# A token-routed experts stage whose weights go through DRAM instead of TensorE, and one convolved chunk instead of two

## The chip, the cores and the metric

One core of one Trainium2 chip runs the whole program. Its engines work side by side and meet through semaphores: TensorE (PE), VectorE (DVE), ScalarE (ACT), GpSimd (POOL) and SyncE (SP), which only issues DMAs here. The metric is the device time of one execution in microseconds. The kernel before takes 200.36 us, the median of 3 runs (200.31 to 200.74).

## The reference, cut to what matters

The input is 1024 tokens (16 sequences of 64) of 128 values, with a context of 1024 tokens of 96. Four blocks follow one another, each added to the tokens with a gate:

```
x = x + tanh(g_xattn[0]) * xattn0(ctx, layernorm(x), mask)   # 2 heads, normalised q and k, keys from ctx and x
x = x + tanh(g_ffn[0])   * ffn0(layernorm(x))                # the feed-forward
x = x + tanh(g_xattn[1]) * xattn1(layernorm(x), ctx)         # 16 heads of 64
x = x + tanh(g_ffn[1])   * experts(layernorm(x))             # 8 experts, top 2, and a shared one

ffn0:     h = silu(depthwise_conv3(bit_linear(x, w1)) + b);  bit_linear(h, w2)    # 512 hidden channels
          bit_linear rounds each token to 8 bits and the weights to -1, 0, 1
experts:  scores = sigmoid(x @ gate.T);  the 2 best of scores + bias are taken
          routed = x * score;  out += (silu(routed @ w1[e].T) * (routed @ w3[e].T)) @ w2[e].T * score
          shared = silu(x @ sw1.T) * (x @ sw3.T) @ sw2.T
```

## The kernel before, in words

The tokens are 8 tiles of 128, in two halves `g` of 4 tiles (512 tokens). Most work is done for one half at a time, with the channels on the partitions and the 512 tokens along the free dimension, so that a matmul fills one PSUM bank of 512 f32. All matrices but a few are f32; such a matmul is two instructions in the trace.

The order of all work is written out in four strings at the top of the file, one for each of PE, ACT, DVE and POOL, and PE_BANKS gives each PE step its bank or banks. A step is a name and indices: `h0.0.2` is the up-projection of the feed-forward, half 0, chunk 2. Each engine goes through its list in order; a step waits for the semaphore of the steps that it needs, and a PE step also until its bank has been read by whatever empties it (the table EMPTIED). Each engine's queue is thus in order, and the strings say what stands behind a waiting step. SP has its own order of DMAs in the code.

The steps that matter here, in the order of the program:

- `kT1`, `v1`: the second attention's keys and values, 16 + 16 steps of one 512-column matmul each. They need only the context, so they are used to fill PE's time in the first attention and the feed-forward.
- The feed-forward: `xqT` transposes the quantised tokens, `h0.g.c` makes chunk c of 4 (128 channels). The depthwise convolution over 3 neighbouring tokens is done in one of two ways. For a chunk in CONV, PE does it: the ternary weights are multiplied by the three taps (`wtap`, POOL), and `h0` is three matmuls, over all tokens and over tokens shifted to either side (504 columns); `silu0` (ACT) then reads the bank. For the others `h0` is one matmul, `yb` (ACT) scales the bank twice, for the middle tap and the left one, `conv` (DVE) adds the right one, `tap` (POOL) the left one, and `silu0` reads that sum. `zT` transposes the result for the maximum of each token (`amc`, `am2`, DVE), `s2b` spreads the scale, `zq` (DVE) rounds, `f0` is the down-projection, `x2` the new tokens. `stats.2`, `xb.1`, `rstd.2` and `xnorm.2` normalise them, `xT1` transposes, and `qT1.g.c` are the queries' 8 steps.
- The second attention: for each tile `S1` (64 short matmuls), `max1`, `sub1`, `exp1`, `sum1`, `rcp1`, `norm1` (POOL), `P1T`, `pv1` (64 short matmuls), `y1` (8 matmuls), `x3`, `stats3`.
- The experts: `xT3` transposes the normalised tokens, `gate` is the gating matmul, `gsig` the tanh, and `router` (DVE) a chain of small steps that ranks the 8 scores of each token and gives a weight for each expert, zero where it isn't taken. The weight is then split into three bf16 parts (`cs`), `cwT` transposes them to 24 rows, `cwT_out` copies them, and `cwb.g.e` is a bf16 matmul of a selection matrix `sel` with those rows, which puts expert e's weight for each of the 512 tokens on all partitions. `xs` (DVE) multiplies the tokens by the bank once for G and once more for U (`xs2`), since the weight is applied before and after the expert. `G`, `U`: the two projections. `silu`, `hid` (their product), `f1` the down-projection, which adds up over experts in two banks. Experts 1 to 8 are routed, step 0 is the shared one, with no weight. xs and xs2 have 3 buffers each.

## Time and profile before

| | |
|---|---|
| median of 3 runs | 200.36 us (200.31 to 200.74) |
| the profiled execution | 200.57 us, span 198.8 us |
| instructions | 5182 |
| the chain that ended last | PE 80%, DVE 7%, ACT 6%, POOL 3% |
| ACT, of the span | 110.5 us, 56% |
| HBM | 6.35 MB read, 0.52 MB written |

The span is the time from the first to the last instruction in the profile; 1.8 us of the execution lie around it. A busy share says how long an engine had an instruction in work. Matmuls overlap, so that the time from the start of one group to the start of the next is what it costs PE, while the group's own time has the end of its last matmul in it. "PEld" is the load of the stationary operand, which runs beside. A name like `bank<-lnT,yz` reads out<-in; views of one buffer have the buffer's name: the tap weights and all of the feed-forward's y and z are `yz`, as are the queries and the experts' silu and hid; xs and xs2 are `v`; the weights w1 and w3 of the experts are `wc`, and so are the keys' and values'.

### The profile page before, as it was taken

Reading aid. Unit: us, or ns where it says so; the run is one execution under the profiler, and the core shown is the slowest. Engines: PE = TensorE matmul, PEld = TensorE weight load, DVE = VectorE, ACT = ScalarE, POOL = GpSimd, SP = SyncE. Lnnn points to the kernel's source line nnn. Section 1 sums busy time; section 2 is a strip of 40 time slices with the busy share of each in tenths; the row PEclk is TensorE's granted clock in tenths of the full one; section 3 lists DMA queues with packets and bytes.
Section 4 is the critical chain, followed back from the end, with each engine's and each line's share of the span. In section 5 each row is a group of like instructions: output and inputs, shape, how many; then the busy total and the mean of one; then the engine's idle time right before and its main releaser. Section 6 shows DMA issues by size and latency. Waiting matters only on the chain.

```text
span 198.8 us, 5182 instructions
## 1 busy us (share of the span) xinstructions
PE 190.4 (96%) x2112; PEld 126.0 (63%) x2112; DVE 141.6 (71%) x352; ACT 110.5 (56%) x225; POOL 64.0 (32%) x78
## 2 busy tenths in 40 slices
PE   7999999998999999899999999999999999999993
PEld 4435788763645555436578999989555654756663
DVE  1598567842658798765899999875799775669523
ACT  2577887898689555554967778754342222212110
POOL 7877696355061054050334355630200000000000
PEclk9999999999999999999999999999999999999999
DMA  5991000000040000700000000000000000010001
GB/s 176 342 335 70 3 2 0 5 3 0 0 119 3 0 0 0 241 0 5 0 3 7 5 3 3 3 3 0 3 2 0 0 3 0 0 53 0 3 0 53
DMA packets 3657, 7.20 MB, mean 36 GB/s; under 512 B 369, under 2 KB 1874, under 8 KB 3634
## 3 DMA queue, kind: packets, MB, share of 16 engines
q1 hardware_dynamic: 2912, 5.82, 8.9%
q10 hardware_dynamic: 722, 1.06, 1.6%
q8 instruction: 17, 0.28, 0.6%
q14 instruction: 6, 0.05, 0.1%
HBM read 6.35 MB, written 0.52 MB: 35 GB/s over the span
## 4 chain that ended last, share of the span: by engine, by line
PE 80%; DVE 7%; ACT 6%; POOL 3%; issue 2%; DVEq 0%
PE bank L904 68%; PE bank L900 9%; ACT layer L529 2%; PE bank L909 2%; ACT xn L548 2%; DVE xn L651 1%; POOL rs L432 1%; DVE stats L669 1%; DVE x L748 1%; ACT L577 1%; POOL xb L451 1%; DVE x L798 1%; POOL rs L435 1%; PE bank L1031 0%; DVE conv_ws L716 0%
## 5 line engine op out<-in xcount | busy, mean ns | idle before, releaser
L638 ACT ACTIVATE yz<-bank 128x512 f32<-128x512 f32 x18 | 10.6, 597 | 36.5 <-PE bank L904 36.3
L904 PE MATMUL bank<-v,wc 128*128 128x512 f32 x64 | 30.3, 595 | 0.0
L473 POOL TENSOR_TENSOR layer<-layer,rr 128x512 f32<-128x512 f32 x16 | 16.5, 1045 | 24.4 <-DVE rr L825 24.4
L904 PEld LDWEIGHTS bank<-w,yz 128*128 128x128 f32 x144 | 18.3, 191 | 7.6 <-issue 6.5
L884 DVE TENSOR_TENSOR yz<-yz,bank 128x512 f32<-128x512 f32 x18 | 12.3, 685 | 10.8 <-PE bank L904 7.0
L904 PE MATMUL bank<-w,yz 128*128 128x128 f32 x144 | 19.9, 281 | 0.0
L904 PEld LDWEIGHTS bank<-v,wc 128*128 128x128 f32 x64 | 11.2, 191 | 9.2 <-issue 8.8
L900 PE MATMUL bank<-ident,layer 128*128 128x128 f32 x104 | 15.9, 280 | 0.7 <-POOL layer L468 0.6
L904 PE MATMUL bank<-ctxT,wc 96*128 96x512 f32 x32 | 15.3, 600 | 0.6 <-issue 0.6
L904 PE MATMUL bank<-xT,w_q 128*128 128x512 f32 x32 | 15.1, 603 | 0.7 <-issue 0.7
L904 PE MATMUL bank<-wc,ctxT 96*128 96x512 f32 x32 | 15.6, 596 | 0.0
L904 PE MATMUL bank<-w_o,layer 128*128 128x128 f32 x128 | 15.6, 277 | 0.0
L904 PEld LDWEIGHTS bank<-w_o,layer 128*128 128x128 f32 x128 | 14.8, 192 | 0.1
L900 PEld LDWEIGHTS bank<-ident,layer 128*128 128x128 f32 x104 | 11.3, 141 | 3.2 <-issue 2.1
L873 DVE TENSOR_TENSOR v<-xT,bank 128x512 f32<-128x512 f32 x16 | 10.9, 682 | 3.3 <-PE bank L904 3.3
L591 ACT ACTIVATE yz<-bank 128x512 f32<-128x512 f32 x16 | 9.5, 595 | 6.1 <-PE bank L904 5.9
L503 ACT ACTIVATE kT<-bank 128x512 f32<-128x512 f32 x16 | 9.7, 604 | 5.7 <-PE bank L904 5.7
L804 DVE TENSOR_REDUCE nm<-bank 128x8 f32<-128x512 f32 x16 | 10.5, 675 | 3.3 <-PE bank L904 3.3
L614 ACT ACTIVATE layer<-bank 128x512 f32<-128x512 f32 x16 | 8.9, 595 | 4.8 <-PE bank L904 4.8
L595 ACT ACTIVATE layer<-layer 128x512 f32<-128x512 f32 x16 | 10.1, 630 | 2.4 <-DVE layer L816 2.3
L874 DVE TENSOR_TENSOR v<-v,bank 128x512 f32<-128x512 f32 x16 | 11.0, 687 | 0.6
L816 DVE TENSOR_TENSOR layer<-bank,nm 128x512 f32<-128x512 f32 x16 | 10.8, 680 | 0.8 <-PE bank L900 0.4
(157 smaller groups left out, 374.9 us busy)
## 6 DMA issues: line engine op xcount, KB each, us to landing
wc<-in_w_dram SPq DMA_DIRECT2D x2, 576.0 KB, 4.3
w<-in_w_dram SPq DMA_DIRECT2D x1, 576.0 KB, 3.6
x<-in_x_dram ACTq DMA_DIRECT2D x2, 256.0 KB, 5.4
w<-in_w_dram SPq DMA_DIRECT2D x1, 512.0 KB, 8.3
w_q<-in_wq_dram SPq DMA_DIRECT2D x1, 512.0 KB, 9.8
w_o<-in_wo_dram SPq DMA_DIRECT2D x1, 512.0 KB, 10.5
out_dram<-xq SPq DMA_DIRECT2D x4, 128.0 KB, 1.8
ctxT<-in_ctxT_dram SPq DMA_DIRECT2D x2, 192.0 KB, 6.0
```

The costliest lines, as they stand in the source:

```text
L473: done(pool.tensor_tensor(e, e, rr1[:, u, :].unsqueeze(2).broadcast_to([P, C1, HD]), ALU.mult), *step)
L503: done(act.activation(kT1[:, g, c, :], ps("kT1", g, c)[:, :], ACT.Copy), *step)
L591: done(act.activation(qT1[:, g, c, :], ps("qT1", g, c)[:, :], ACT.Copy), *step)
L595: done(act.activation(E1[:, u % 4, :], E1[:, u % 4, :], ACT.Exp, scale=HD**-0.5), *step)
L638: done(act.activation(sl[:, i % 3, :], ps("G", g, e)[:, :], ACT.Silu), *step)
L804: done(dve.tensor_reduce(nm1[:, u, :], grouped(ps("S1", u // 2, n=u % 2)[:, :], HD), AX.X, ALU.max, negate=True), *step)
L816: done(dve.tensor_tensor(grouped(E1[:, u % 4, :], HD), grouped(ps("S1", u // 2, n=u % 2)[:, :], HD), nm1[:, u, :].unsqueeze(2).broadcast_t ...
L873: link(dve.tensor_tensor(xs[:, i % 3, :], xT3[:, half_tokens(g)], b[:, :], ALU.mult))
L874: done(dve.tensor_tensor(xs2[:, i % 3, :], xs[:, i % 3, :], b[:, :], ALU.mult), *step)
L884: done(dve.tensor_tensor(hd[:, i % 4, :], sl[:, i % 3, :], ps("U", g, e)[:, :], ALU.mult), *step)
L900: i = pe.transpose(out[0:n_out, n * P:(n + 1) * P], src, ident[:, :])
L904: return pe.matmul(out, lhsT, rhs, start=start, stop=stop, skip_group_check=True)
```

## The change

Two things are changed, and with them the order of all steps.

First, CONV is (3,) instead of (2, 3): chunk 2 takes the way of chunks 0 and 1. The tap weights shrink to one chunk.

Second, the experts' weights are no longer split and no longer spread by PE. `cwT` transposes the f32 weights themselves to 8 rows; SP writes a half's rows to a DRAM tensor, waits for that, and reads each row back to all 128 partitions, into `cwb`, which lies in the buffer of the keys `kT1` (so SP also waits for the half's score steps). `xs` reads it from there, and the second product, `xs2`, is a step of its own on POOL, which the U of that expert waits for.

```diff
@@ (the order: the four strings and the banks are new throughout)
-CONV = (2, 3)
+CONV = (3,)
...
-        cwT = sb("cwT", [24, T * P], bf16)
+        cwT = sb("cwT", [E, T * P])
+
+        cw_d = nc.dram_tensor("cw_rows_dram", [E, T * P], f32).ap()
...
+        cwb = kT1
...
             sp.dma_start(w3[:, :, :], w3_d.rearrange("p (e d) -> p e d", d=P)).then_inc(s["in_w3"], 16)
+
+            for g in range(2):
+                for t in tiles(g):
+                    need(sp, "S1", t)
+                need(sp, "cwT_out", g)
+                sp.dma_start(cw_d[:, half_tokens(g)], cwT[:, half_tokens(g)]).then_inc(s["cw_out"], 16)
+                sp.wait_ge(s["cw_out"], 16 * (g + 1))
+                for e in range(1, EN):
+                    sp.dma_start(cwb[:, g, e - 1, :], cw_d[e - 1:e, half_tokens(g)].broadcast_to([P, HN])
+                                 ).then_inc(s[f"in_cw{g}_{e}"], 16)
...
                 elif name == "consts2":
-                    link(pool.memset(identb[:, :], 0.0))
-                    link(pool.affine_select(out=identb[:, :], in_=identb[:, :], compare_op=ALU.not_equal, fill=1.0,
-                                            base=0, pattern=[[-1, P]], channel_multiplier=1))
...
-                    i = pool.memset(sel[:, :, :], 0.0)
-
-                    for n in range(3):
-                        link(i)
-                        i = pool.affine_select(out=sel[:, :, :], in_=sel[:, :, :], compare_op=ALU.not_equal,
-                                               fill=1.0, base=-E * n, pattern=[[-1, E], [0, P]],
-                                               channel_multiplier=1)
...
+                elif name == "xs2":
+                    g, e = a
+                    i = g * E + e - 1
+                    need(pool, "xs", g, e)
+                    if i >= 3:
+                        need(pool, "U", (i - 3) // E, (i - 3) % E + 1)
+                    done(pool.tensor_tensor(xs2[:, i % 3, :], xs[:, i % 3, :], cwb[:, g, e - 1, :], ALU.mult), *step)
...
-                    link(dve.tensor_copy(cs[:, tt, 0:8], cw[:, tt, :]))
-                    link(dve.tensor_tensor(cres[:, tt, :], cw[:, tt, :], cs[:, tt, 0:8], ALU.subtract))
-                    link(dve.tensor_copy(cs[:, tt, 8:16], cres[:, tt, :]))
-                    done(dve.tensor_tensor(cs[:, tt, 16:24], cres[:, tt, :], cs[:, tt, 8:16], ALU.subtract), *step)
...
                 elif name == "xs":
-                    dve.wait_ge(*at["cwb", g, e])
                     if i >= 3:
                         need(dve, "G", *old)
-                        need(dve, "U", *old)
+                        need(dve, "xs2", *old)
...
-                    b = ps("cwb", g, e)
-                    link(dve.tensor_tensor(xs[:, i % 3, :], xT3[:, half_tokens(g)], b[:, :], ALU.mult))
-                    done(dve.tensor_tensor(xs2[:, i % 3, :], xs[:, i % 3, :], b[:, :], ALU.mult), *step)
+                    wait(dve, s[f"in_cw{g}_{e}"], 16)
+                    b = cwb[:, g, e - 1, :]
+                    done(dve.tensor_tensor(xs[:, i % 3, :], xT3[:, half_tokens(g)], b, ALU.mult), *step)
...
                 elif name == "cwT":
-                        i = pe.transpose(out[0:24, m * HD:(m + 1) * HD].bitcast(bf16), cs[:, t, :], identb[:, :])
-                elif name == "cwb":
-                    i = mm(out[:, :], sel[:, e - 1, :], cwT[:, half_tokens(g)])
+                        i = pe.transpose(out[0:E, m * P:(m + 1) * P], cw[:, t, :], ident[:, :])
...
                     if e > 0:
-                        need(pe, "xs", g, e)
+                        need(pe, "xs" if name == "G" else "xs2", g, e)
```

The order of PE at the entry to the experts. Before, from the last scores' transposition on (`ident,cw` and `identb,cs` are the weights' transposition, `xT,wc` the shared expert, `v,wc` routed G and U, `w,yz` f1, `w_o,layer` the output projection y1, `layer,v` pv1):

```order
L900 MATMUL bank<-ident,layer 128x128 x4
L904 MATMUL bank<-layer,v 64x64 x32
L904 MATMUL bank<-w,xT 128x8 x4
L904 MATMUL bank<-layer,v 64x64 x32
L904 MATMUL bank<-w_o,layer 128x128 x16
L1098 MATMUL bank<-identb,cs 24x128 x4
L904 MATMUL bank<-xT,wc 128x512
L904 MATMUL bank<-cwT,sel 128x512 x5
L904 MATMUL bank<-xT,wc 128x512
L904 MATMUL bank<-v,wc 128x512 x4
L900 MATMUL bank<-ident,xn 128x128 x4
```

And in the new kernel:

```order
L900 MATMUL bank<-ident,layer 128x128 x4
L904 MATMUL bank<-w_o,layer 128x128 x8
L904 MATMUL bank<-layer,v 64x64 x32
L900 MATMUL bank<-ident,layer 128x128 x4
L1097 MATMUL bank<-ident,cw 8x128 x4
L904 MATMUL bank<-xT,wc 128x512
L900 MATMUL bank<-ident,layer 128x128 x4
L904 MATMUL bank<-w_o,layer 128x128 x8
L904 MATMUL bank<-xT,wc 128x512
L904 MATMUL bank<-layer,v 64x64 x32
L904 MATMUL bank<-w,yz 128x128 x4
L904 MATMUL bank<-v,wc 128x512 x3
```

One y1 and one pv1, which stood ahead of the weights' transposition, are now behind it, between it and the first routed G, with the shared expert's G, U and f1; the broadcasts are gone.

PE in the feed-forward's second half up to the scores, before (`lnT,w_upq` and `lnT,yz` are h0, the latter with taps, `ident,yz` zT, `ident,scale_z` s2b, `w_downq,yz` f0, `ident,xn` xT1, `xT,w_q` the queries, `kT,yz` the scores S1, `ctxT,wc` and `wc,ctxT` kT1 and v1):

```order
L900 MATMUL bank<-ident,yz 128x128 x12
L904 MATMUL bank<-ctxT,wc 128x512
L904 MATMUL bank<-wc,ctxT 128x512 x2
L1031 MATMUL bank<-ident,scale_z 128x128 x4
L900 MATMUL bank<-ident,xn 128x128 x4
L904 MATMUL bank<-xT,w_q 128x512 x3
L904 MATMUL bank<-w_downq,yz 128x128 x16
L904 MATMUL bank<-xT,w_q 128x512 x5
L900 MATMUL bank<-ident,xn 128x128 x4
L904 MATMUL bank<-kT,yz 64x64 x32
```

And in the new kernel:

```order
L904 MATMUL bank<-wc,ctxT 128x512
L900 MATMUL bank<-ident,yz 128x128 x4
L900 MATMUL bank<-ident,xn 128x128 x4
L900 MATMUL bank<-ident,yz 128x128 x4
L904 MATMUL bank<-xT,w_q 128x512 x2
L1031 MATMUL bank<-ident,scale_z 128x128 x4
L904 MATMUL bank<-xT,w_q 128x512 x5
L904 MATMUL bank<-w_downq,yz 128x128 x16
L904 MATMUL bank<-xT,w_q 128x512
L904 MATMUL bank<-kT,yz 64x64 x64
L900 MATMUL bank<-ident,xn 128x128 x4
```

Two score steps have moved ahead of the second half's transposition of the normalised tokens, and its zT steps are spread out, the last one behind the first half's.

POOL, from the feed-forward's additions (`yz<-yz`, the taps) to the second half's rstd, before:

```order
L462 TENSOR_TENSOR yz<-yz 128x8x63 x4
L451 TENSOR_TENSOR xb<-x,rows 128x512
L427 TENSOR_SCALAR rs<-mv 128x4
L435 TENSOR_TENSOR rs<-rs,minus_half 128x4
L451 TENSOR_TENSOR xb<-x,rows 128x512
L427 TENSOR_SCALAR rs<-mv 128x4
L435 TENSOR_TENSOR rs<-rs,minus_half 128x4
```

And in the new kernel:

```order
L462 TENSOR_TENSOR yz<-yz 128x8x63 x5
L451 TENSOR_TENSOR xb<-x,rows 128x512
L427 TENSOR_SCALAR rs<-mv 128x4
L435 TENSOR_TENSOR rs<-rs,minus_half 128x4
L462 TENSOR_TENSOR yz<-yz 128x8x63
L451 TENSOR_TENSOR xb<-x,rows 128x512
L427 TENSOR_SCALAR rs<-mv 128x4
L435 TENSOR_TENSOR rs<-rs,minus_half 128x4
```

The last tap stands behind the first half's bias sum (`xb`) and rstd.

DVE from the first half's xnorm ahead of the experts (`xn`) to the first router (`sc<-ez`; `nm` is the maximum, `layer` the subtraction, `rr` sums and reciprocals, `x<-bank` x3), before:

```order
L651 TENSOR_SCALAR xn<-x,mv,rs 128x128 x4
L681 BN_STATS stats<-x 128x6
L682 BN_AGGR mv<-stats 128x2
L833 SCALAR_TENSOR_TENSOR x<-bank,gates,xb 128x128
L681 BN_STATS stats<-x 128x6
L682 BN_AGGR mv<-stats 128x2
L841 TENSOR_SCALAR sc<-ez 128x32
```

And in the new kernel:

```order
L657 TENSOR_SCALAR xn<-x,mv,rs 128x128 x4
L810 TENSOR_REDUCE nm<-bank 128x8 x2
L822 TENSOR_TENSOR layer<-bank,nm 128x512 x2
L831 RECIPROCAL rr<-rr 128x8
L827 TENSOR_REDUCE rr<-layer 128x8
L831 RECIPROCAL rr<-rr 128x8
L839 SCALAR_TENSOR_TENSOR x<-bank,gates,xb 128x128
L827 TENSOR_REDUCE rr<-layer 128x8
L687 BN_STATS stats<-x 128x6
L688 BN_AGGR mv<-stats 128x2
L831 RECIPROCAL rr<-rr 128x8
L847 TENSOR_SCALAR sc<-ez 128x32
```

Two maxima, two subtractions and two sums, which stood ahead of the xnorm, are now between it and the router.

## Rows read from the trace of the kernel before

**Rows 1.** The page: busy time of the engines, share of the span, instructions.
```profile
PE 190.4 (96%) x2112; PEld 126.0 (63%) x2112; DVE 141.6 (71%) x352; ACT 110.5 (56%) x225; POOL 64.0 (32%) x78
```

**Rows 2.** Busy time by stage; columns: stretch, its length, engines, PEclk, DMA share, GB/s.
```profile
80.00:90.00 10.00, 8.39 (x35) 3.85 (x34) 6.97 (x21) 5.38 (x9) 2.53 (x3) 1.00 0.35 120
90.00:132.00 42.00, 41.95 (x1072) 34.77 (x1072) 36.44 (x80) 30.08 (x53) 17.76 (x18) 1.00 0.01 4
...
141.00:195.00 54.00, 54.00 (x242) 31.79 (x242) 38.10 (x70) 13.78 (x23) 1.26 (x2) 1.00 0.02 6
```

**Rows 3.** The chain of waits in order of time; columns: start us, us, what.
```profile
104.96 1.09 PE bank L904 x64
...
109.57 1.79 PE bank L904 x16
...
140.52 0.32 PE bank L1098 x4
```

**Rows 4.** Timeline of PE, one convolved chunk; columns: start us, us, instruction, count.
```profile
67.32 2.71 PE L904 MATMUL bank<-lnT,yz 128*128 128x512 f32 x6
69.88 1.02 PE L904 MATMUL bank<-lnT,w_upq 128*128 128x512 f32 x2
```

**Rows 5.** Timeline of all engines, the feed-forward's steps.
```profile
56.06 0.69 ACT L565 ACTIVATE yz<-bank,conv_ws 128x512 f32<-128x512 f32 x1
56.20 0.74 DVE L766 SCALAR_TENSOR_TENSOR yz<-bank,conv_ws,yz 128x504 f32<-128x504 f32 x1 [0.24 <-ACT yz L566]
...
59.17 1.26 POOL L462 TENSOR_TENSOR yz<-yz 128x504 f32<-128x504 f32 x1
61.00 0.63 ACT L577 ACTIVATE yz<-yz 128x512 f32<-128x512 f32 x1
66.89 0.60 PE L1031 MATMUL bank<-ident,scale_z 128*128 128x128 f32 x4
67.67 0.77 ACT L566 ACTIVATE yz<-bank,w,conv_ws 128x512 f32<-128x512 f32 x1
70.04 1.23 DVE L790 TENSOR_SCALAR yz<-yz 128x2048 bf16<-128x2048 f32 x1
```

**Rows 6.** Timelines of PE and DVE, from the second half's scales to its queries.
```profile
78.23 1.08 DVE L651 TENSOR_SCALAR xn<-x,mv,rs 128x128 f32<-128x128 f32 x4
79.13 0.60 PE L1031 MATMUL bank<-ident,scale_z 128*128 128x128 f32 x4
...
89.93 0.63 PE L900 MATMUL bank<-ident,xn 128*128 128x128 f32 x4 [0.87 <-DVE xn L651]
```

**Rows 7.** Timeline of PE, the first broadcasts.
```profile
141.83 1.25 PE L904 MATMUL bank<-cwT,sel 24*128 24x512 bf16 x5
143.01 1.12 PE L904 MATMUL bank<-xT,wc 128*128 128x512 f32 x2
...
147.94 0.39 PE L904 MATMUL bank<-cwT,sel 24*128 24x512 bf16 x1
148.25 0.94 PE L904 MATMUL bank<-w,yz 128*128 128x128 f32 x6
```

**Rows 8.** DMA issues from 78 us on: KB each, median us from issue to landing.
```profile
wc<-in_w_dram SPq DMA_DIRECT2D x2, 576.0 KB, 4.3
out_dram<-xq SPq DMA_DIRECT2D x4, 128.0 KB, 1.8
```

**Rows 9.** Timeline of DVE, the router of the first half, ahead of the conversions.
```profile
135.94 0.18 DVE L841 TENSOR_SCALAR sc<-ez 128x32 f32<-128x32 f32 x1 [2.32 <-ACT ez L622]
...
138.78 0.18 DVE L855 CAST cs<-cw 128x32 bf16<-128x32 f32 x1
```

**Rows 10.** The second product on DVE; columns: count, busy us, mean ns, idle before.
```profile
L874 DVE TENSOR_TENSOR v<-v,bank 128x512 f32<-128x512 f32 x16 | 11.0, 687 | 0.6
```

**Rows 11.** Timelines of DVE and POOL, 15 to 19 us.
```profile
15.64 3.18 DVE L651 TENSOR_SCALAR xn<-x,mv,rs 128x128 f32<-128x128 f32 x4 [0.89 <-POOL rs L435]
...
15.97 2.51 POOL L451 TENSOR_TENSOR xb<-x,rows 128x512 f32<-128x512 f32 x2
```

More of the change, by code:

```diff
@@ L97 @@
            "qT1": "qT1_out", "S1": "sub1", "P1T": "P1T_out", "pv1": "oT1_out", "y1": "x3", "xT3": "xT3_out",
-           "gate": "gsig", "cwT": "cwT_out", "cwb": "xs", "G": "silu", "U": "hid", "f1": "out"}
+           "gate": "gsig", "cwT": "cwT_out", "G": "silu", "U": "hid", "f1": "out"}
 def results(step):
@@ L164, in build_program @@
         before = sb("before", [P, E, E])
-        sel = sb("sel", [24, E, P], bf16)
         idle = sb("idle", [P, 256], bf16)
```

122 lines of the change are left out of this document (58 added, 64 removed), and 9 rows, old and new, of the table PE_BANKS.

## The prediction

> **What bounds the kernel now.** I read the page's busy shares first, then the busy time by stage, then the chain of waits, and last the timelines of single engines at the places that the change touches. The shares say that TensorE (PE) is the only candidate: 190.4 of 198.8 us, at a granted clock of 1.00 in every stage below (2.4 GHz, the higher of its two levels), while VectorE (DVE) has 71%, ScalarE (ACT) 56% and GpSimd (POOL) 32% [rows 1]. By stage [rows 2]: in the experts' stage (141 to 195) PE is busy for all of its 54 us, DVE for 38.1 and POOL for 1.3. In the second attention (90 to 132) PE has 41.95 of 42.00, DVE 36.4. The one stretch in which PE waits for others is the end of the feed-forward, 80 to 90, with 8.39 of 10. The chain of waits agrees: the page gives PE 80% of it. So work taken off PE is worth its full time, unless what takes its place comes late; work put on DVE or POOL costs only where it delays a piece that PE wants next.
>
> **Part 1, the convolution of chunk 2.** An f32 matmul is two instructions in the trace. A chunk convolved by PE is 6 of them, begun at 67.32 and over at 69.88 [rows 4]: 2.56 us, or 0.43 each. Without the two shifted taps it is 2. Gone are 4 per half, 8 in all: 8 x 0.43 = 3.4 us. In return each half gets, for that chunk, two ACT passes over the bank (0.69 and 0.77), a DVE step of 0.74, a POOL addition of 1.26, and a silu of 0.63 instead of 0.77 [rows 5]. ACT and DVE have room; it is the latency that counts. First half: the quantised input comes when it did (its own chain through x1, statistics and the normalisation isn't changed), PE has 1.7 us less to do, so I place its scale transposition, which was at 66.89, at about 65, and the int8 rounding that ended at 71.27 (70.04 + 1.23) at 69.1 [rows 5]. Second half: DVE does two of the conv steps only behind that rounding (70.6), POOL's taps end at 72.4, then the bias sum 1.27 and the rstd 1.3 bring it to 75.1, and only then comes the third tap: 76.4. Silu, transposition, maximum and the four small steps to the scale (0.63, 0.6, 0.7, 0.8 with hand-overs) give 79.4, and the transposition of the scales stands behind a 0.86 us matmul: about 80.0, where it was at 79.13 [rows 6]. From there to the transposition that opens the second half's queries it took 10.8 us (79.13 to 89.93, with three waits of PE inside); the same 10.8 gives 90.8. But two score steps (64 short matmuls, 1.09 us, each [rows 3]) stand ahead of it in the new order, which were behind it. So at that point the new kernel is 2.2 - 0.9 = 1.3 us ahead, not 3.4: I give 2.1 back. Bounds: if this chain comes 1.2 us sooner, nothing is given back; if the whole latency of a third chunk (0.69 + 0.77 + 0.74 + 1.26 + 0.63 = 4.1) goes on it, 5.3.
>
> **Part 2, the weights' broadcast.** PE spread each expert's weights over the partitions by a bf16 matmul, 16 in all. Five in a row took 1.18 us (141.83 to 143.01), a single one 0.31 (147.94 to 148.25), and three 0.75 [rows 7]. The groups are 5, 3, 2, 2 and four single: 4.25 us, I take 4.3; the bounds are 16 x 0.24 = 3.8 and 16 x 0.31 = 5.0. The transposition of the weights, 4 instructions of bf16 in 0.32 us [rows 3], becomes f32 at the 0.11 of this kernel's other 128-column transpositions: + 0.1 per half, 0.2. Four small DVE conversions behind the router go, the first of them 0.18 [rows 9]; the next part counts the router without them.
>
> **Part 3, what comes instead, and where it is late.** SP, which had nothing to do between its last weight load and the output, now waits for the transposed weights, writes them to DRAM (16 KB), waits, and issues 8 reads of 256 KB, each a row spread over 128 partitions. SP's output stores are behind this, but they come with the end of a half, some 20 us later, and cost nothing. The trace has no store followed by a read of it. Below: the output stores of 128 KB land in 1.8 us; the 128 KB more of a read add 0.3 to 0.4 by the two 576 KB weight loads, which took 4.3 together (2.5 us more for 1024 KB more). Above: those loads' 4.3 itself [rows 8]. I take 1.8 and 2.2, near the store's row, since nothing else uses the queue then. From the end of the transposition of half 0: 0.2 to ACT, 0.6 copy, 0.1, 1.8, 0.1, 2.2, and 0.7 for the first xs: 5.7 us. PE's order has beside it the shared expert's G and U (0.86 each), a transposition 0.44, an output projection 1.79 and 64 short matmuls 1.09 [rows 3], and an f1 step, 8 instructions of 0.11 with the switch, 0.99: 6.0. Just covered. In half 1 the cover is 6 matmuls of 0.86 and 3 steps of 0.89 = 7.9, against 5.7 + 1.3 (its first user is a U, which needs xs2 too): covered. Ahead of it there is a wait of another kind. In the new DVE order the router of half 0 stands behind xnorm (1.1), two maxima, two subtractions and two sums of nearly 0.7 each (as the products of the same size, [rows 10]), an x3, a statistics piece and reciprocals of 1.0 together, 6.2 us after the xnorm's start, and takes 2.8 itself (from 135.94 to 138.78, [rows 9]): 9.0. PE starts the xT3 transposition 1.1 after the same moment and has from there 0.44 + 1.79 + 0.97 + 0.44 + 1.79 + 1.09 + 0.44 = 7.0 of work up to the weights' transposition: 8.1. That leaves about 0.9 us of wait.
>
> xs2 (16 steps of DVE, 0.69 each [rows 10]) goes to POOL, where an addition of two f32 tiles of this size takes 1.26 to 1.27 (tap and bias rows, [rows 5, 11]): 16 x 1.27 = 20 us on an engine that had 1.3 us of work in this stage. An expert costs PE 2 x 0.86 + 0.89 = 2.6 us, POOL 1.3, DVE 0.69 + 0.69 = 1.4, so the rate is safe and only the front of a half can hurt: at the first three experts. I put 0.7 there, between 0 and the 2.3 of the rival below.
>
> Here a property of the two engines has to be weighed. In the trace four xnorm pieces of DVE took 3.18 us beside two POOL additions that ran from 15.97 to 18.48, and 1.08 with POOL idle [rows 6, 11]. So the one can shut the other out. The old xs and xs2 read one operand from a PSUM bank; the new xs reads both from SBUF, beside a POOL step that reads SBUF. The Trainium skill (SBUF — State Buffer, Who interferes with whom) says that exactly this pair contends: a DVE instruction with two SBUF inputs and a GpSimd one that reads SBUF go one after the other, whoever is first. By that rule the sum would be the rival C below, without it the forecast; whether two SBUF inputs are enough no row of before shows.
>
> **Small edits at nothing.** POOL's constants get shorter in the first 8 us, but PE is fed by DMA and the k projections then. The taps' load and product are halved. The second attention: PE at 41.95 of 42 with DVE at 36.4 leaves DVE 5.6 us of slack, I count the new order there as neutral, within 1 us either way. Were DVE to fall behind, each of its 2.2 us units (max, sub, sum, reciprocal) would show on PE.
>
> **Sum.** The profiled execution took 200.57 us, for a span of 198.8. 200.57 - 3.4 - 4.3 + 0.2 = 193.1; + 2.1 (feed-forward) + 0.9 (router) + 0.7 (front of the experts) = 196.8. The median of the three runs is 200.36, 0.2 below the profiled one; so 196.6 for the median.
>
> **Rivals.**
> B, nothing is given back: the feed-forward chain keeps its time and both fronts are covered: 193.1 + 0.5 = 193.6. For it speaks that PE is full in every other stage, so fillers do hide chains in this kernel; against it that the one stretch with idle PE is just behind the place that gets longer.
> C, the mutual exclusion of xs and xs2: at the front the third xs comes after 3 x 0.7 + 2 x 1.3 = 4.7 us from the first landing instead of 2.4, a wait of 2.3 in half 0, half of that in half 1: 196.8 - 0.7 + 2.3 + 1.2 = 199.6. In steady work xs, xs2 and hid in a row would be 2.65, PE's 2.6, so hardly more.
> D, slower: the round trip through DRAM. The wait of PE at the first routed G of half 0 is W + R - 4.3, with W and R the store's and the first read's landing (6.0 of cover less 1.7 for all else), in half 1 W + R - 4.9. At 4.3 each, as the two weight loads took, that is 4.3 + 3.7 = 8.0 on top of 196.1: 204.1. It decides from W + R = 6.9 on, where the time is that of before. For it speaks that 8 reads are issued at once and may delay the first; against it the 1.8 of all four output stores. The skill's page DMA: Bandwidth & Descriptors (Anatomy of one DMA) has a fixed 2.0 us plus bytes by 436 GB/s; by that W + R would be 4.6, some 0.3 us of wait.
> E, the feed-forward gives back 5.3 instead of 2.1, the upper bound above: 200.0. For it speaks that the third tap waits for POOL behind the rstd; against it that ACT, DVE and POOL work on the other chunks side by side.
>
> **How the numbers follow.** The forecast 0.52, B 0.17, C 0.13, D 0.09, E 0.09. What can be told from no change is about 0.2%, 0.4 us. The forecast, B, and most of C and E lie below 200.0: faster 0.83. Within 0.2%: 0.05, from the upper ends of C and E. Slower: D and small shares of C and E together, 0.12. The range 193.4 to 200.3 takes in B, C and E and leaves D out, and with it a little of each side.
>
> **What would show it.** PE's instructions: 8 fewer of lnT with 504 columns, none on sel; PE busy near 183 us. The transposition to the second half's queries at about 90.8 (earlier: B; at 93 or more: E). The store on the weights' rows landing in 1.8 and the first read in 2.2 (D wrong), PE's gap ahead of the first routed G under 1 us. xs at 0.69 beside an xs2 of 1.27; if xs shows 1.2 or more, or xs2 nearly 2, C is at work. A first gap of several us in the experts' stage, or a granted clock below full speed behind it, would make the forecast wrong.

## The result and the profile after

The new kernel takes 202.9 us (median of 4 runs, 202.35 to 203.82), the kernel before 200.55 beside it (4 runs, 200.31 to 201.37): a ratio of 1.011, 95% interval 1.007 to 1.016. It is slower; the forecast was 196.6, with 193.4 to 200.3 as its range. The profiled execution took 202.96 us, with a span of 201.1.

The page of the new kernel: busy time of the engines, and the granted clock and PE's busy tenths in 40 slices of 5 us.

```profile
PE 185.5 (92%) x2088; PEld 124.3 (62%) x2088; DVE 139.6 (69%) x330; ACT 111.2 (55%) x229; POOL 82.5 (41%) x90
...
PE   7999979989999995996998999998999699999993
...
PEclk9999999999999999699999999999999999999999
```

PE has 4.9 us less to do than before [rows 1], yet the span grew by 2.3. One slice, 80 to 85, has a 6 in the clock's row: a granted clock of 0.6 of full speed. By stage (columns as in [rows 2], which answers to it):

```profile
75.00:80.00 5.00, 3.09 (x19) 2.06 (x18) 4.17 (x8) 2.41 (x6) 3.07 (x4) 1.00 0.36 108
...
82.00:84.00 2.00, 2.00 (x5) 0.85 (x4) 0.00 (x0) 0.72 (x2) 0.00 (x0) 0.50 0.00 0
...
141.00:195.00 54.00, 51.04 (x297) 31.30 (x295) 33.30 (x53) 13.99 (x25) 23.01 (x18) 1.00 0.27 84
```

PE works 3.09 of 5 us at the end of the feed-forward, then shows half clock (0.50 of 2.4 GHz, the level of 1.2), and is idle for 3.0 of the 54 us of the experts' stage, where it was busy for all of them. PE's timeline from the feed-forward's end on, beside [rows 6]:

```profile
79.24 0.63 PE L900 MATMUL bank<-ident,xn 128*128 128x128 f32 x4 [1.91 <-DVE xn L657]
79.71 0.60 PE L900 MATMUL bank<-ident,yz 128*128 128x128 f32 x4
80.60 3.24 PE L904 MATMUL bank<-xT,w_q 128*128 128x512 f32 x4 [0.30 <-DVE amc L778]
83.64 1.04 PE L1031 MATMUL bank<-ident,scale_z 128*128 128x128 f32 x4
...
95.00 0.66 PE L900 MATMUL bank<-ident,xn 128*128 128x128 f32 x4 [1.92 <-DVE xn L657]
...
138.51 0.60 PE L1097 MATMUL bank<-ident,cw 128*8 128x128 f32 x4 [0.61 <-DVE cw L858]
...
145.42 1.95 PE L904 MATMUL bank<-v,wc 128*128 128x512 f32 x4 [0.19 <-DVE v L874]
147.79 1.10 PE L904 MATMUL bank<-v,wc 128*128 128x512 f32 x2 [0.42 <-DVE v L874]
...
155.33 1.10 PE L904 MATMUL bank<-v,wc 128*128 128x512 f32 x2 [0.26 <-POOL v L470]
158.11 0.63 PE L900 MATMUL bank<-ident,xn 128*128 128x128 f32 x4 [1.69 <-DVE xn L657]
```

Four query instructions at 80.60 take 3.04 us to the start of the next group, where 4 x 0.43 = 1.7 is usual. In the experts' stage the longest wait is for the second half's xnorm, and DVE's and POOL's rows say why. DVE's timeline, then the groups by line in that stage (count, busy us, mean ns, idle before):

```profile
77.05 2.04 DVE L657 TENSOR_SCALAR xn<-x,mv,rs 128x128 f32<-128x128 f32 x4 [0.82 <-POOL rs L435]
...
154.10 3.86 DVE L657 TENSOR_SCALAR xn<-x,mv,rs 128x128 f32<-128x128 f32 x4
...
L470 POOL TENSOR_TENSOR v<-v,kT 128x512 f32<-128x512 f32 x16 | 21.8, 1378 | 26.9 <-DVE v L874 16.0 <-PE bank L904 10.9
L874 DVE TENSOR_TENSOR v<-xT,kT 128x512 f32<-128x512 f32 x16 | 13.9, 890 | 4.9 <-POOL v L470 1.8 <-PE bank L904 1.5 <-DMA kT<-cw_rows_dram 1.3
```

xnorm's four pieces take 3.86 us beside POOL products, 2.04 beside one tap, 1.08 otherwise [rows 6]; xs takes 890 ns where a product of this size took 687 [rows 10], xs2 1378 instead of 1260 or so.

**Landmarks.** For all that follows I cut each kernel's span at three places of PE's timeline: the transposition of the first half's scales (P), that of the second half's normalised tokens ahead of its queries (Q), and that of the first half's weights (R). In microseconds:

```
kernel            P      P to Q  Q to R  R to end  clock below 1.00 in
before            66.89  23.04   50.52   58.35     no slice
after             66.73  28.27   43.51   62.6      80-85
after, fill       65.95  26.52   43.58   64.35     155-160
tap moved         65.75  26.87   43.35   62.7      no slice
no DRAM           65.15  28.27   43.52   61.5      80-85, 75-80 little
xs2 on DVE        64.70  26.58   43.86   71.6      behind 170
fill, apart       66.99  26.52   44.00   62.6      no slice
no xs2            64.90  26.53   43.95   58.8      no slice
no xs2, no DRAM   65.04  26.52   43.52   57.7      no slice
weight late       65.45  26.53   43.52   66.6      behind 170
hybrid            64.63  26.54   43.79   61.2      no slice
```

The new order moves one step of the keys and values (0.86 us, three steps against two) from ahead of P to behind it, two score steps (2.2 us) from behind Q to ahead of it, and 5.1 us of work (P1T 0.44, y1 1.79 twice, pv1 1.09) from ahead of R to behind it. Less these, the new kernel against the one before: P +0.7, P to Q +2.2, Q to R +0.3, R to the end -0.9; together +2.3, the growth of the span. The work that the change takes off PE is still in these differences, so each of them is what is left after the gain.

### The profile page after: what moved, and what is told of

Its sections match the earlier page's. It is cut to its first block, busy times and chain, and to the rows that moved or that the text cites. A ratio compares the mean times of both kernels' runs of the same rounds, so it can differ in the third digit from the quotient of the medians.

```text
span 201.1 us, 5157 instructions
## 1 busy us (share of the span) xinstructions
PE 185.5 (92%) x2088; PEld 124.3 (62%) x2088; DVE 139.6 (69%) x330; ACT 111.2 (55%) x229; POOL 82.5 (41%) x90
## 4 chain that ended last, share of the span: by engine, by line
PE 61%; DVE 13%; POOL 11%; issue 6%; DMA 3%; ACT 3%; SPq 1%; DVEq 0%; POOLq 0%; ACTq 0%
PE bank L904 50%; PE bank L900 8%; DVE xn L657 4%; POOL v L470 3%; DMA kT<-cw_rows_dram 3%; DVE v L874 2%; PE bank L909 2%; POOL rs L435 2%; POOL rq L443 2%; ACT layer L536 1%; POOL xb L451 1%; DVE yz L794 1%; POOL yz L462 1%; PE bank L1031 1%; DMA cw_rows_dram<-cwT 1%
## 5 line engine op out<-in xcount | busy, mean ns | idle before, releaser
L470 POOL TENSOR_TENSOR v<-v,kT 128x512 f32<-128x512 f32 x16 | 21.8, 1378 | 26.9 <-DVE v L874 16.0
L904 PE MATMUL bank<-v,wc 128*128 128x512 f32 x64 | 30.9, 601 | 1.3 <-POOL v L470 0.7
L904 PE MATMUL bank<-w,yz 128*128 128x128 f32 x144 | 18.9, 278 | 0.0
L904 PEld LDWEIGHTS bank<-v,wc 128*128 128x128 f32 x64 | 10.7, 190 | 11.4 <-issue 10.2
L904 PE MATMUL bank<-ctxT,wc 96*128 96x512 f32 x32 | 17.2, 665 | 0.5 <-issue 0.5
L874 DVE TENSOR_TENSOR v<-xT,kT 128x512 f32<-128x512 f32 x16 | 13.9, 890 | 4.9 <-POOL v L470 1.8
L904 PE MATMUL bank<-xT,w_q 128*128 128x512 f32 x32 | 16.7, 647 | 0.3 <-DVE amc L778 0.3
L900 PEld LDWEIGHTS bank<-ident,layer 128*128 128x128 f32 x104 | 11.8, 142 | 6.9 <-issue 3.9
L904 PE MATMUL bank<-w_o,layer 128*128 128x128 f32 x128 | 15.6, 275 | 0.0
L657 DVE TENSOR_SCALAR xn<-x,mv,rs 128x128 f32<-128x128 f32 x24 | 13.0, 604 | 1.9 <-POOL rs L435 1.9
L462 POOL TENSOR_TENSOR yz<-yz 128x504 f32<-128x504 f32 x6 | 7.5, 1264 | 15.5 <-DVE yz L772 15.5
```

Of the source, the lines that this page charges most:

```text
L462: done(pool.tensor_tensor(yv[:, :, 1:S], yv[:, :, 1:S], grouped(z[:, g, c, :], S)[:, :, 0:S - 1], ALU.add), *step)
L470: done(pool.tensor_tensor(xs2[:, i % 3, :], xs[:, i % 3, :], cwb[:, g, e - 1, :], ALU.mult), *step)
L657: return dve.tensor_scalar(dst[:, t, :], src[:, t, :], mv[:, k, t, 0:1], rs[:, k + 1, t:t + 1], ALU.subtract, ALU.mult)
L874: done(dve.tensor_tensor(xs[:, i % 3, :], xT3[:, half_tokens(g)], b, ALU.mult), *step)
L900: i = pe.transpose(out[0:n_out, n * P:(n + 1) * P], src, ident[:, :])
L904: return pe.matmul(out, lhsT, rhs, start=start, stop=stop, skip_group_check=True)
```

## Experiments

Where no other comparison is named, a ratio is to the kernel before, run beside it.

**1. Each half of the change alone, in the old order.** `old_one_chunk` is the kernel before with

```diff
-CONV = (2, 3)
+CONV = (3,)
```

and chunk 2's steps put beside those of chunks 0 and 1.

> The kernel before with the first part of the change alone: chunk 2 through ACT, DVE and POOL, its steps put beside those of chunks 0 and 1 in the old orders (the second half's tap ahead of the bias sum and rstd), the rest of the old orders kept. Theory F (the latency of a third chunk costs as much as PE saves in any order): within 1 us of 200.5, at most 1 us faster. Rival O (only the new order's place for the last tap and the fillers cost): 3.4 less, 197 to 198.

Measured: 205.98 us (205.66 to 206.55), ratio 1.024 (1.016 to 1.032). The page's clock row:

```profile
PEclk9999999999995797999999999999999999999999
```

Both theories missed, F by 4.5 us. Three slices between 61 and 82 us are below full speed, where the kernel before has none, and the added time lies ahead of Q: P is at 70.63 instead of 66.89, P to Q 25.06 instead of 23.04, the rest as before within 0.3. PE waits 2.37 us at 62.4 and 2.20 at 75.2, and the lower clock stands behind such waits. How the 5.3 us divide into waits and clock isn't shown. `old_dram` keeps the two chunks and changes the experts alone:

```diff
-  cwb.0.1 cwb.0.5 ... (16 steps of PE)
+  xs2.0.1 xs2.0.3 rstd.3.1 xs2.0.4 ... (16 steps of POOL), store and reads on SP
```

> The kernel before with the weights' way through DRAM alone: two chunks convolved by TensorE, the old orders, the 16 broadcasts dropped from TensorE's order, xs2 on GpSimd in the order of the xs. Theory O (an edit is worth its TensorE time wherever its order stands): 200.65 - 4.3 + 0.2 + about 1 = 197.5. Theory F (the gain hangs on the order that covers the trip): behind the weights' transposition the old order has two matmul steps, 1.7 us, ahead of the first routed one, which is a U and needs xs2: 0.2 + 0.6 + 1.5 + 3.3 + 0.7 + 1.3 = 7.6, so a wait of near 6 us in half 0, and with the exclusion 1 to 3 more: 202 to 206.

Measured: 207.18 us (206.0 to 209.13), ratio 1.030 (1.025 to 1.035): 1.2 above theory F's range, and on its side of the two. PE's timeline behind the weights' transposition:

```profile
142.59 0.60 PE L1051 MATMUL bank<-ident,cw 128*8 128x128 f32 x4
143.03 1.88 PE L858 MATMUL bank<-xT,wc 128*128 128x512 f32 x4
150.80 2.05 PE L858 MATMUL bank<-v,wc 128*128 128x512 f32 x2 [5.89 <-POOL v L424]
```

The wait of 5.89 us is the near 6 that theory F worked out, and in the stretches 145 to 150 and 150 to 155 the clock is at 0.71 and 0.61. Of the traced execution's excess 2.4 us lie ahead of P already, 5.6 behind R. Neither half is a gain by itself in the old order; alone they cost 5.3 and 6.4 us, and together, in the order made for them, 2.3. So what an edit is worth depends on the order around it.

**2. Chunk 2 back on PE, in the new order** (`conv_two`):

```diff
-CONV = (3,)
+CONV = (2, 3)
```

> The new kernel with chunk 2 convolved by TensorE again (its yb, conv and tap steps left out of the orders, the orders otherwise as they are). PE has 3.4 us more to do. Theory F (the chain through the third chunk, its tap behind the rstd, and the clock that falls in the wait behind it cost more than PE saves): the transposition to the second half's queries comes 3 us or more earlier than 95.0, no clock below full speed, and the time falls by 0.5 to 2 us, to 201 to 202.4. Rival O (it is the new order that costs, not the chunk): 3.4 us of PE work come on top and the time rises by 1 to 3 us, to 204 to 206.

Measured: 204.87 us (203.57 to 206.0), ratio 1.016 (1.006 to 1.026), so 2.0 more than the new kernel and in rival O's range: within the new order, taking the chunk off PE is a gain. Of the chunk's 3.4 us of PE the new kernel keeps 2.0 and gives 1.4 back. The wait ahead of Q is still there without the third chunk (2.13 us, Q at 94.55), and so is the lower clock, 0.66 in 95 to 100.

**3. The clock.** `fill_xt1` puts matmuls on zeros where PE would wait:

```diff
                 elif name == "xT1":
+                    for _ in range((16, 16)[a[0]]):
+                        pe.matmul(out[:, 0:256], idle[:, 0:P], idle[:, :], start=True, stop=True)
                     pe.wait_ge(*at["xnorm", 2, a[0]])
```

> The new kernel with 16 matmuls on zeros (256 columns, bf16, 1.8 us in all) on PE in its wait for each half's normalised tokens, into the bank that the transposition writes next. Theory H (the 1.7 us that PE's steps took longer at 80.6 to 84.5 is a clock at 1.2 GHz, granted after PE had been mostly idle from 77.3 to 80.6): the granted clock stays at full speed, those steps take 1.72 and 0.44 us again, and as they are on the chain the time falls by 1.5 to 2 us, to 201.0 to 201.4. Rival: the slower clock has another cause (the two weight loads of 576 KB in the same stretch) and stays: no change, or up to 1 us more where the filling is longer than the wait.

Measured: 200.25 us (199.25 to 203.26, 10 runs), ratio 0.998 (0.994 to 1.003), 2.6 less than the new kernel, where theory H had 1.5 to 2. Its stretch from 75 to 85 (columns as in [rows 2]):

```profile
75.00:80.00 5.00, 4.62 (x34) 3.43 (x33) 4.16 (x8) 2.26 (x4) 2.38 (x3) 1.00 0.54 174
80.00:85.00 5.00, 5.00 (x16) 2.31 (x16) 3.62 (x10) 2.62 (x5) 0.00 (x0) 1.00 0.16 65
```

Every execution also lists its mean granted clock. The new kernel's four have 0.983 to 0.991; of the ten with the fill seven have 0.997 or more and a median of 200.18, three have 0.99 and 202.03 to 203.26. So a stretch at the lower level costs about 2 us, as the landmarks have it (28.27 - 26.52 = 1.75). The rest of the 2.6 isn't explained. Nor is the lower level certain to follow a gap: the trace of "xs2 on DVE" has the same idle places, no fill, and 1.00 there, with P to Q at 26.58. The two weight loads, the rival's cause, are the same in all of these.

The control, the kernel before with the same fill (`before_fill`):

> The kernel before, with the same 16 idle matmuls ahead of each transposition to the queries (1.7 us of TensorE's time each where it would not wait anyway). It had a granted clock of 1.00 at the end of the feed-forward. Theory H (the matmuls help the new kernel only by keeping the clock up there): nothing to gain, and up to 2 x 1.7 less the waits that stand there (about 1): same to slower, 200.6 to 203.0. Rival (idle matmuls at that place help any order): 198 to 200.

Measured: 202.55 us (202.34 to 204.06), ratio 1.012 (1.008 to 1.015). All four executions have 1.00, as without the fill, and P to Q is 25.39 instead of 23.04: where no clock is lost, the idle matmuls cost their time. Theory H holds on both sides, but for the size of the gain.

**4. The third tap** (`tap_early`):

```diff
 POOL
-tap.1.0 tap.1.2 xb.1.0 rstd.2.0 tap.1.1 xb.1.1
+tap.1.0 tap.1.2 tap.1.1 xb.1.0 rstd.2.0 xb.1.1
 DVE
-conv.1.0 conv.1.2 x2.0 stats.2.0 amc.1.0 conv.1.1
+conv.1.0 conv.1.2 conv.1.1 x2.0 stats.2.0 amc.1.0
```

> The new kernel with the second half's third left tap put directly behind the other two on GpSimd, ahead of the bias sum and rstd, and its right tap on VectorE ahead of x2. Theory T (the third chunk was late because it stands behind the rstd and runs beside the normalisation, 2.04 us instead of 1.08): the scales' transposition comes 2 to 3 us sooner and the time falls to 200 to 201.5. Rival (the whole chain through x2, statistics, rstd and xnorm of the first half only moves behind instead, and the clock falls all the same): 202.3 to 204.

Measured: 203.49 us (201.16 to 204.04), ratio 1.013 (1.008 to 1.018): the rival. DVE's timeline shows the collision gone and the wait in its place:

```profile
77.29 1.11 DVE L641 TENSOR_SCALAR xn<-x,mv,rs 128x128 f32<-128x128 f32 x4 [2.26 <-POOL rs L419]
```

xnorm is 0.9 us shorter and its rstd 1.2 later; P to Q is 26.87, against 26.52 with the collision. POOL's work is in series there, and which of its steps comes first moves the wait only. The one execution with a clock of 1.00 took 201.16, the three with 0.99 took 203.1 to 204.0: experiment 3 again.

**5. xs2 moved to DVE** (`xs2_on_dve`):

```diff
-done(pool.tensor_tensor(xs2[:, i % 3, :], xs[:, i % 3, :], cwb[:, g, e - 1, :], ALU.mult), *step)
+done(dve.tensor_tensor(xs2[:, i % 3, :], xs[:, i % 3, :], cwb[:, g, e - 1, :], ALU.mult), *step)
```

> The new kernel with the second product (xs2) on DVE, right behind its xs wherever the orders allow it; the rest as it is. Theory P (DVE and POOL exclude each other in the experts' stage: xs 0.89 us instead of 0.69, the second half's xnorm 3.86 instead of 1.1): xs falls to 0.69, that xnorm to 1.1, PE's idle time in 141 to 195 falls from 5 us to about 2, and the time by 2 to 3.5 us, to 199.5 to 201. Rival D (the first read's landing, 3.2 us instead of 2.2, and the 5.1 of the others): the gaps stay, since the reads do; under 1 us gained, and the 16 x 0.6 us more on DVE may cost some of it.

Measured: 209.95 us (208.51 to 210.49), ratio 1.042 (1.033 to 1.051). The rows came out as theory P said (xs 687 ns, xnorm 1.11 us), the time did not. DVE's timeline, then PE's:

```profile
149.49 0.69 DVE L858 TENSOR_TENSOR v<-v,kT 128x512 f32<-128x512 f32 x1 [3.41 <-PE bank L888]
150.10 0.69 DVE L851 TENSOR_TENSOR v<-xT,kT 128x512 f32<-128x512 f32 x1
...
152.26 2.81 PE L888 MATMUL bank<-v,wc 128*128 128x512 f32 x6 [2.02 <-DVE v L851]
```

An xs2 waits until PE's U has left its buffer, and on DVE all that stands behind it waits too, xs for the next G among it. The run tells nothing on what the exclusion costs.

**6. The exclusion by itself** (`ports`). Behind the last output DVE and POOL run phases, both meeting ahead of each: four VectorE instructions of one form, alone or beside four POOL products of two 128x512 tiles.

```diff
+PHASES = (("none", 1), ("two", 0), ("two", 1), ("psum", 0), ("psum", 1), ("one", 0), ("one", 1), ("small", 0), ("small", 1), ("none", 1))
```

> The new kernel with a tail behind its last output, in which VectorE and GpSimd run alone or side by side, phase after phase, both meeting ahead of each: GpSimd products of two 128x512 f32 tiles in SBUF, x4, and beside them four VectorE instructions: products with two SBUF operands, products with one SBUF and one PSUM operand, a tensor_scalar of 128x512, and of 128x128. Theory P1 (only a VectorE instruction with two SBUF operands shuts GpSimd out): product with two SBUF operands 0.69 alone and 1.2 to 2 beside GpSimd, with a PSUM operand 0.69 in both, the tensor_scalars unchanged by GpSimd. Theory P2 (the f32 tensor_scalar too, as xnorm's rows say: 3.86 and 3.18 where 1.08 is usual): the tensor_scalar of 128x128, 0.27 alone, is 0.5 to 1.0 beside GpSimd, the 128x512 too. Under both the PSUM form stays.

DVE's timeline (`kT<-kT` has both operands in SBUF, `kT<-kT,bank` one in PSUM, `kT,mv,rs` is the form of xnorm), each form first alone, then beside POOL:

```profile
207.70 2.43 DVE L920 TENSOR_TENSOR kT<-kT 128x512 f32<-128x512 f32 x4
...
210.30 5.62 DVE L920 TENSOR_TENSOR kT<-kT 128x512 f32<-128x512 f32 x4
...
217.50 2.42 DVE L923 TENSOR_TENSOR kT<-kT,bank 128x512 f32<-128x512 f32 x4
...
220.09 2.42 DVE L923 TENSOR_TENSOR kT<-kT,bank 128x512 f32<-128x512 f32 x4
...
225.66 1.81 DVE L926 TENSOR_SCALAR kT<-kT,mv,rs 128x512 f32<-128x512 f32 x4
...
227.64 4.61 DVE L926 TENSOR_SCALAR kT<-kT,mv,rs 128x512 f32<-128x512 f32 x4
...
233.84 1.01 DVE L929 TENSOR_SCALAR kT<-kT,mv,rs 128x128 f32<-128x128 f32 x4
...
235.02 3.95 DVE L929 TENSOR_SCALAR kT<-kT,mv,rs 128x128 f32<-128x128 f32 x4
```

And POOL's: alone, beside the two-operand form, beside the PSUM form, beside the small one.

```profile
202.38 4.92 POOL L491 TENSOR_TENSOR kT<-kT 128x512 f32<-128x512 f32 x4 [13.04 <-DVE idle L915]
...
210.46 6.58 POOL L491 TENSOR_TENSOR kT<-kT 128x512 f32<-128x512 f32 x4 [2.35 <-DVE idle L933]
...
220.26 4.94 POOL L491 TENSOR_TENSOR kT<-kT 128x512 f32<-128x512 f32 x4 [2.33 <-DVE idle L933]
...
235.19 4.92 POOL L491 TENSOR_TENSOR kT<-kT 128x512 f32<-128x512 f32 x4 [0.80 <-DVE idle L933]
```

Theory P2, in full. The product with two SBUF operands takes 5.62 instead of 2.43 and slows POOL from 4.92 to 6.58; with one operand in PSUM neither notices the other. The tensor_scalar, which has one large operand, is shut out as well. Each VectorE instruction loses 0.7 to 0.8 us whatever its length, so the short ones suffer most: four pieces of 0.25 take 3.95, about one for each of POOL's products of 1.23, and POOL loses nothing. The Trainium skill (SBUF — State Buffer, Who interferes with whom) names both forms, the product with two SBUF inputs and the tensor_scalar in its 2-port modes, and frees the one with at most one SBUF input; these rows agree with all three.

**7. Taking away the two suspects of the experts' stage.** `no_dram` leaves out the store and the reads, and with them the routing weights: xs and xs2 multiply by the tokens' own tile.

```diff
-wait(dve, s[f"in_cw{g}_{e}"], 16)
-b = cwb[:, g, e - 1, :]
+need(dve, "cwT_out", g)
+b = xT3[:, half_tokens(g)]
```

> The new kernel without the trip through DRAM: no store, no reads; xs and xs2 multiply by the tokens' own tile (SBUF, same size) in place of the weights, as soon as the transposed weights are copied. Left out of the computation: the routing weights in the experts' input. Theory P (VectorE and GpSimd shut each other out, the trip is nearly covered): the xs and xs2 rows stay at 0.9 and 1.37, xnorm of half 1 stays above 2.5, and the time falls by no more than 1.5 us: 201.4 to 202.9. Theory R (the reads land too late, 3.2 to 6.4 us, and that is what the experts' stage lost): the stage gets back most of its 5 us, 198 to 200, while the rows of xs2 stay as they are.

Measured: 200.54 us (198.77 to 201.18, 10 runs), ratio 0.997 (0.995 to 1.000), 2.4 less than the new kernel: between the two theories. Of this the stage itself accounts for 1.1 (61.5 against 62.6 behind R); the profiled executions differ by 1.6 already at P, where the two programs are the same.

`no_xs2_fill` has the fill and leaves out the second multiplication by the weights, U taking xs with six buffers:

```diff
-w, loaded, routed = (w1, "in_w1", xs) if name == "G" else (w3, "in_w3", xs2)
+w, loaded, routed = (w1, "in_w1", xs) if name == "G" else (w3, "in_w3", xs)
```

> The new kernel with the idle matmuls (200.25), and GpSimd's second product dropped: U takes xs, six buffers of it. Left out of the computation: the second multiplication by the weights. VectorE's xs and xnorm then have GpSimd idle beside them, and the first U waits for one product. Theory P (what the experts' stage lost, 62.6 us from the weights' transposition to the end where 59.4 was due, is mostly xs2: its exclusion of VectorE and its latency): xs 0.69, xnorm 1.1, the stage 60.3 to 61.0, and 198.0 to 198.8. Theory R (the trip through DRAM): the stage stays above 61.8, 199.4 to 200.3.

Measured: 196.26 us (195.55 to 197.11), ratio 0.973 (0.966 to 0.980). The stage takes 58.8, xs 689 ns, xnorm 1.1 us. More than theory P asked for. `no_both_fill` leaves out the trip as well, and so both uses of the weights:

> The same without the trip through DRAM as well (xs multiplies by the tokens' own tile). Left out of the computation: both uses of the routing weights. Nothing of the change's second part is left but the order. If the two causes are all that the stage lost, it takes 59.4 to 59.8 and the kernel 197.0 to 197.8; if the new order itself waits (theory O2), 60.5 or more, 198.2 to 199.5.

Measured: 195.17 us (194.61 to 195.77), ratio 0.967 (0.961 to 0.973), the stage 57.7, below the 59.4 that I had called due. So the two causes add up: 4.9 us = 1.1 for the trip (62.6 - 61.5, and 58.8 - 57.7 again) and 3.8 for xs2 (62.6 - 58.8, and 61.5 - 57.7 again), and behind R the order itself waits for nothing. These are differences of one trace each, all at a clock of 1.00 behind R. The 57.7 also shows that PE's work behind R fell by more than the 4.1 that I gave it (below).

**8. Ways round it.** `fill_apart`: the second half's xnorm behind the first hid, POOL's fourth xs2 behind it.

```diff
+                    if i >= 3:
+                        need(pool, "xnorm", 3, 1)
```

> The new kernel with the 16 idle matmuls ahead of each transposition to the queries (which brought 200.25) and with the normalisation of the experts' second half kept apart from xs2: it stands behind the first hid on VectorE instead of the third, and GpSimd's fourth xs2 waits for it. Theory P: its four pieces take 1.1 us instead of 3.9, TensorE's wait of 1.7 for them goes, 198.3 to 199.3. Rival: GpSimd's xs2 is then late by as much and TensorE waits for it instead: 200.3 or more.

Measured: 200.11 us (199.29 to 202.11, 12 runs), ratio 0.998 (0.994 to 1.001): nothing gained over the fill alone, and nearer to the rival's 200.3 than to theory P's 199.3. Its xnorm takes 1.11 us, and PE's wait has changed its owner:

```profile
155.78 1.10 PE L894 MATMUL bank<-v,wc 128*128 128x512 f32 x2 [1.58 <-POOL v L460]
```

`late_weight` (with the fill) weights silu's output instead of xs, since U is linear, so that no U waits for POOL (the buffers and waits that go with it are left out here):

```diff
-done(pool.tensor_tensor(xs2[:, i % 3, :], xs[:, i % 3, :], cwb[:, g, e - 1, :], ALU.mult), *step)
+done(pool.tensor_tensor(sl[:, i % 3, :], sl[:, i % 3, :], cwb[:, g, e - 1, :], ALU.mult), *step)
```

> The new kernel with the idle matmuls (200.25) and the second weight applied later: U takes the same product as G, six buffers of it, and GpSimd multiplies silu's output by the weights instead of xs (the same result, since U is linear). VectorE's hid then has a PSUM operand and isn't shut out, only xs is; the first U of a half waits for one product, not for two. The normalisation of half 1 stands behind the first hid and GpSimd's fourth product waits for it. Theory P (waits for xs2 and exclusion are what the experts' stage still loses, 2 to 3 us): 197.5 to 198.7. Rival (the stage's loss is elsewhere, or the new GpSimd step between silu and hid is as late): 199.8 to 201.

Measured: 202.98 us (202.56 to 204.32), ratio 1.014 (1.011 to 1.017), above both theories. The front of half 0 is shorter (R to the second half's weights 24.4 us, against 26.1 in `fill_apart`), the rest 5.7 longer, since hid is late for f1 at the second front and at the end. PE:

```profile
180.48 1.26 PE L890 MATMUL bank<-w,yz 128*128 128x128 f32 x8 [2.25 <-DVE yz L870]
...
196.15 2.94 PE L890 MATMUL bank<-w,yz 128*128 128x128 f32 x24 [1.07 <-DVE yz L870]
```

With the taps moved too (`late_weight_tap`):

> The run beside it with the third taps moved as in the second run of this call: theory T: a further 0.5 to 2 us, 196 to 198; rival: no change or slower, since the idle matmuls already fill the wait.

Measured: 204.38 us (202.11 to 205.3), ratio 1.018 (1.013 to 1.022): no gain, as in experiment 4.

`hybrid_fill` takes the good part of each: silu's output is weighted for the first three routed experts of half 0 alone, all others go by xs2.

> The new kernel with the idle matmuls, and for the first three routed experts of half 0 alone the second weight applied to silu's output (as in the late-weight run, whose front was 1.7 us shorter but whose later part was 5.7 longer); all others by xs2 as before, the second half's xnorm apart from it. Theory P: the front's gain without the later loss: 198.2 to 199.0, which would beat both kernels. Rival (the three products of silu delay hid and f1, or xs2 of the fourth expert comes late for U): 199.8 to 201.

Measured: 199.18 us (197.77 to 200.69, 6 runs), ratio 0.986 (0.980 to 0.993): the same computation, and faster than both kernels. That is theory P, 0.2 above its range; the gain over the new kernel is 3.7 us, of which the fill accounts for 2.6.

## Why the prediction was wrong, step by step

The forecast for the profiled execution was 196.8, it took 202.96. By the landmarks the 6.2 us are: +1.7 up to P, +2.5 from P to Q, -0.6 to R, +2.6 behind R. The last is 4.9 us of waits where 0.7 stood, less 1.6 by which PE's work came out lower.

- **PE's work falls by 3.4 and 4.3: the instructions went as forecast, the second size was too small.** Eight 504-column instructions are gone, none is on `sel`. But in the stage from R on, freed of every wait, the kernel has 57.7 us where before had 58.35 + 5.1 = 63.45: 5.7 less, not 4.1. Some 0.8 us of the difference can be seen in the rows of before: an f1 step behind a broadcast takes 0.99 to 1.09 from its start to the next, one elsewhere 0.89, and six stand so. The rest stays open.

```profile
157.78 1.16 PE L904 MATMUL bank<-w,yz 128*128 128x128 f32 x8
158.77 1.88 PE L904 MATMUL bank<-v,wc 128*128 128x512 f32 x4
...
188.48 1.05 PE L904 MATMUL bank<-w,yz 128*128 128x128 f32 x8
189.37 1.02 PE L904 MATMUL bank<-v,wc 128*128 128x512 f32 x2
```

- **The first half's scales at about 65: the number was near, by luck.** Eleven other traces of the same program up to there have 64.6 to 67.3, median 65.5. But PE has 1.7 us less to convolve ahead of P and the 0.86 of the moved step less as well, which I had not counted, so 66.89 should have become 64.3; 1.1 us were lost on the way, and where stays open. (The rounding behind it, put at 69.1, is 69.4 by the same shift.) The profiled execution came later still, at 66.73, through its first 15 us: the first 16 key matmuls take 6.9 to 7.4 us in ten of the others, 8.9 in this one and 9.2 in `fill_apart`. In the kernel before they take some 6.6 (its row of 9.04 us has 20). PE's weight loads in the timelines, in this trace and in that of before:

```profile
7.44 0.34 PEld L904 LDWEIGHTS bank<-ctxT,wc 96*128 96x128 f32 x1 [0.52 <-issue]
...
7.09 0.19 PEld L904 LDWEIGHTS bank<-ctxT,wc 96*128 96x128 f32 x1 [0.24 <-issue]
```

  Up to 9.1 us a matmul of the new kernel's trace takes 0.85, as at the granted clock of 0.50 in 82 to 84, although the page gives 1.00 there. What makes the start slow in some executions stays open. An estimate: without its 2.0 us the execution would have taken 201.0, still above the range.
- **The feed-forward gives 2.1 back: the mechanism was right, the term too small.** Without the clock's part 3.3 are given back up to Q: the 1.1 ahead of P, and 2.2 from P to Q (26.5, where 23.04 + 2.2 + 0.86 - 1.7 = 24.4 would be nothing given back). The new order puts the first half's query transposition ahead of zT, so PE waits 1.91 for an xnorm that is behind POOL's rstd; I had placed the chain's own steps and not asked what the steps between would do. The scales' transposition, put at 80.0 or P + 15.0, came at P + 15.6 where the clock stayed up (80.25 to 81.55 with P at 64.6 to 66.0), and at 83.64 here.
- **A granted clock below full speed was named as what would make the forecast wrong, behind the experts' gap.** It came elsewhere, behind the idle time of the feed-forward, and cost 1.75 us. No term stood for it, and this is the step that was missing. The kernel before had 1.00 in every slice of its trace, and from 6 us on no wait of PE above 0.9; the traces with longer waits have in most cases a slice of 0.5 to 0.8 behind one of them.
- **The second attention is neutral, router wait 0.9:** held, 0.3 us in all, with a wait of 0.61 at the weights' transposition.
- **The trip through DRAM:** the store landed in 1.46 us (1.8 forecast), the first xs began 3.3 after the first read's issue (2.2 forecast); the sixteen reads took 3.1 to 6.4, median 5.1, eight of them issued in 3.7 us. The store in the chain of waits, and the line of the reads:

```profile
139.82 1.46 DMA cw_rows_dram<-cwT
...
DMA to landing us min/median/max: 3.1/5.1/6.4
```

  W + R = 4.7, under the 6.9 from which rival D decides. Its share of the miss is 1.1 us by experiment 7. The kernel came out slower, as D had it, but not through D. The Trainium skill's figures (DMA: Bandwidth & Descriptors, Anatomy of one DMA) gave an estimate of 4.6 for the sum, near the measured 4.7, but by parts that missed on either side: 2.0 for the store, measured 1.46, and 2.6 for a read, measured 3.3. The page fits its figures to DMAs that GpSimd issues; these are issued by SP.
- **0.7 at the front of the experts: the step that failed most.** It stood for what xs2 on POOL costs at the front of a half, and xs2 measured 3.8. I gave rival C the exclusion with 0.13, and its price (2.8 more than the forecast) was near. What I had not seen is that the f32 xnorm is shut out too, although its rows stood in [rows 11]: 3.18 us beside two POOL additions. I read them as a sign of what might happen to xs, not as what would happen to the xnorm that the new order places beside xs2. How much of the 3.8 is exclusion and how much the 1.3 us that each U waits more for a product of POOL isn't settled: `fill_apart` took away the largest collision and gained nothing.

Of the rivals, B fell and D fell. C was at work. E was so only in part: 3.3 given back where it had 5.3, and moving the third tap, for which it stood, gained nothing (experiment 4). I had priced them as alternatives, each alone below before's time; C, a part of E and the clock together are above it, and the chance of slower, 0.12, left that out.

## What to carry to other kernels

Time taken off the bounding engine is only yours if the work that takes its place stays hidden, and two late chains add up: price the rivals together as well as singly. A granted clock of 1.00 before a change doesn't carry over to the changed kernel; each gap that the change opens has to carry the chance of a slower stretch behind it, here 1.75 us. Before moving a product to GpSimd, list the VectorE steps that will stand beside it: here the products with two SBUF operands and the tensor_scalars were shut out, the product with a PSUM operand was not. And compare executions by distances between landmarks, as their starts differ.
